# Grouped attention with weight tiles in six steps by twos and two units sooner, outputs ahead of the turned input, and the first slot in the scores' banks

**Trace summary.** How to read it: one execution, slowest core, us unless ns; L and a number is a source line. 1 busy time by engine, 2 the same in 40 slices (tenths; PEclk the granted TensorE clock), 3 DMA queues, 4 the chain that set the end, 5 groups by cost and what they waited for, 6 DMA issues and landing times. The chain is left out here.

```text
span 3317.4 us, 54068 instructions
## 1 busy us (share of the span) xinstructions
PE 2834.3 (85%) x20468; PEld 1995.4 (60%) x20468; DVE 2096.6 (63%) x3763; ACT 1114.1 (34%) x2348; POOL 452.7 (14%) x516
## 2 busy tenths in 40 slices
PE   7999999999975799967799999996668888846998
PEld 4666566566553777754455555554567777726664
DVE  5544544644528667644366776667478888946774
ACT  3333333343332223222245444444233223201222
POOL 0110111011012100000012122122122222200000
PEclk9999999999997899977899999998788888867999
DMA  6100100110015554371423333332600000026441
GB/s 233 44 32 12 43 32 12 43 39 36 6 40 172 159 141 136 99 229 41 144 98 131 131 122 103 119 107 76 189 19 23 18 18 18 24 88 191 167 141 49
DMA packets 103179, 292.17 MB, mean 88 GB/s; under 512 B 33481, under 2 KB 56681, under 8 KB 93457
## 3 DMA queue, kind: packets, MB, share of 16 engines
q1 hardware_dynamic: 75408, 220.09, 19.8%
q0 software_dynamic: 18704, 53.14, 5.4%
q10 hardware_dynamic: 8848, 16.10, 1.9%
HBM read 246.24 MB, written 43.04 MB: 87 GB/s over the span
## 5 line engine op out<-in xcount | busy, mean ns | idle before, releaser
L2074 PE MATMUL bank<-ffn_qT,ffn_wgu 128*128 128x112 bf16 x4096 | 245.9, 231 | 55.5 <-DVE ffn_gs L2257 46.1
L2074 PEld LDWEIGHTS bank<-ffn_qT,ffn_wgu 128*128 128x128 fp8e4 x4096 | 241.7, 109 | 61.8 <-issue 59.3
L1462 DVE TENSOR_REDUCE latent_nmax<-bank 112x1 f32<-112x487 f32 x128 | 85.2, 665 | 269.1 <-PE bank L1327 261.3
L1828 POOL TENSOR_SCALAR grouped_probs<-grouped_probs,grouped_rsum 112x375 f32<-112x375 f32 x256 | 149.4, 603 | 766.7 <-DVE grouped_rsum L1882 766.7
L1878 DVE TENSOR_REDUCE grouped_nmax<-bank 112x1 f32<-112x375 f32 x256 | 122.4, 541 | 129.5 <-PE bank L1705 127.7
L2204 POOL TENSOR_TENSOR ffn_h<-ffn_sl,ffn_us 128x448 f32<-128x448 f32 x64 | 138.9, 2171 | 405.4 <-ACTq L2159 219.1
L1288 PEld LDWEIGHTS bank<-latent_hT,latent_wq 128*128 128x128 f32 x1536 | 180.3, 195 | 9.5 <-issue 9.1
L1288 PE MATMUL bank<-latent_hT,latent_wq 128*128 128x112 f32 x1536 | 179.5, 278 | 0.0
L1251 POOL TENSOR_SCALAR latent_probs<-latent_probs,latent_rsum 112x487 f32<-112x487 f32 x128 | 88.0, 687 | 659.7 <-DVE latent_rsum L1467 659.7
L2158 ACT ACTIVATE ffn_sl<-ffn_gs,ffn_sgu 128x112 f32<-128x112 f32 x256 | 78.3, 376 | 290.9 <-DVEq L2259 290.8
L1792 ACT ACTIVATE grouped_probs<-bank,grouped_nmax 112x375 f32<-112x375 f32 x256 | 143.3, 572 | 91.1 <-DVE grouped_nmax L1878 91.1
(11 more groups left out here) (397 smaller groups left out, 5776.3 us busy)
## 6 DMA issues: line engine op xcount, KB each, us to landing
grouped_raw<-L_weights SPq DMA_DIRECT2D x24, 2048.0 KB, 8.1
points_spread<-numbers SPq DMA_DIRECT2D x32, 912.0 KB
codes<-grouped_code SPq DMA_DIRECT2D x24, 512.0 KB, 7.2
latent_hT<-ctxT SPq DMA_DIRECT2D x8, 1500.0 KB, 6.9
plain_ctxT<-ctxT POOLq DMA_DIRECT2D x8, 1500.0 KB, 17.8
plain_ctx<-ctx POOLq DMA_DIRECT2D x8, 1500.0 KB, 35.1
grouped_ctxT<-ctxT SPq DMA_DIRECT2D x8, 1500.0 KB, 8.0
latent_xy<-planes SPq DMA_DIRECT2D x8, 1024.0 KB, 8.5
```

The costliest lines, as they stand in the source:

```text
L1828: pool.tensor_scalar(pr[:, g % 2, j, :], pr[:, g % 2, j, :], rsum[:, g % 2, j:j + 1], 1.0, ALU.mult, ALU.mult)\
L2074: mm = pe.matmul(ahead.tile(t)[:, i * Q:(i + 1) * Q], wgu[:, u0 + f // 4, c:c + P], qT[:, k, :], start=(k == 0), stop=(k == KC - 1))
```

**Starting point.**

| what | value |
|---|---|
| median of 3 runs | 3325.47 us (3320.1 to 3327.86) |
| profiled execution's own time | 3318.99 us |
| span of the profile | 3317.4 us |
| PE, DVE, ACT, POOL busy in the span | 85%, 63%, 34%, 14% |
| first slot, 1581 to 1631 us: PE busy, DVE busy, granted clock | 42.53 us, 9.32 us, 0.89 |
| 1631 to 1663 us: the same | 22.09 us, 22.77 us, 0.74 |
| 1663 to 2254 us: the same | 546.72 us, 418.01 us, 0.99 |
| last slot, 2254 to 2338 us: the same | 54.96 us, 53.38 us, 0.84 |
| tail, 2338 to 2361 us: the same | 19.89 us, 13.53 us, 0.83 |

**Task.**

```python
def _L2_xattn_ref(query, key, value, Wq, Wk, Wv, Wo):     # 32 heads, 8 key heads, head size 32
    q = (query @ Wq).reshape(b, sq, 32, 32).transpose(0, 2, 1, 3)
    k = (key @ Wk).reshape(b, sk, 8, 32).transpose(0, 2, 1, 3)
    v = (value @ Wv).reshape(b, sk, 8, 32).transpose(0, 2, 1, 3)
    k, v = jnp.repeat(k, 4, axis=1), jnp.repeat(v, 4, axis=1)
    probs = jax.nn.softmax(jnp.einsum('bhqd,bhkd->bhqk', q, k) * scale, axis=-1)
    out = jnp.einsum('bhqk,bhkd->bhqd', probs, v).transpose(0, 2, 1, 3).reshape(b, sq, 1024)
    return out @ Wo
def quantize_weight(w):                                   # of the feed-forward behind it
    scale = jnp.maximum(jnp.max(jnp.abs(w), axis=-1, keepdims=True) / 7.0, 1e-08)
    return jnp.clip(jnp.round(w / scale), -8.0, 7.0) * scale
...
x = x + tanh(g_xattn[2]) * _L2_xattn_ref(_layernorm(x), ctx, ctx, ...)
```

**Patch.** The plan is rewritten. Weight tiles stand by twos in steps 0, 1, 3 and 4, one in step 6, three in step 7, and none in steps 2 and 5. They belong to units two further on, so that the first slot handles units 0 and 1, and the last slot only unit 23. An output "o" is now an item of the plan, ahead of the turned input in step 2. In the first slot the projections use banks 0 to 5. The loads, stores, measuring and scaling follow, the first square root stands ahead of the loop, and the numbering of the neighbours moves from step 64 to step 61 (with the load it needs). The functions for the engines take the step instead of the batch.

```diff
     HD, QUADS = 32, 8
     DKV = 256
     SCALE = float(HD) ** -0.5
-    N = B * QUADS
+    N, UNITS = B * QUADS, 3 * B
     BEGIN, END = -QUADS, N + 3
-    PLAN = [([("k0", 0)], ["w0"], [("k0", 1), "w1"]),
-            ([("y0", 0)], ["w2"], [("y0", 1)]),
-            ([("y1", 0)], ["w3"], [("y1", 1), "zT", "w4"]),
-            ([("k1", 0)], ["w5"], [("k1", 1)]),
-            ([("q0", 0)], ["w6"], [("q0", 1), "w7"]),
-            ([("q1", 0)], [], [("q1", 1), "w8"]),
-            ([("v0", 0), ("v0", 1)], ["w9"], ["qT", "w10"]),
-            ([("v1", 0), ("v1", 1)], ["w11"], [("v2", 0), ("v2", 1)])]
+    PLAN = [([("k0", 0)], ["w0"], [("k0", 1), "w1", "o"]),
+            ([("y0", 0)], ["w2"], [("y0", 1), "w3", "o"]),
+            ([("y1", 0)], [], [("y1", 1), "o", "zT"]),
+            ([("k1", 0)], ["w4"], [("k1", 1), "w5", "o"]),
+            ([("q0", 0)], ["w6"], [("q0", 1), "w7", "o"]),
+            ([("q1", 0)], [], [("q1", 1), "o"]),
+            ([("v0", 0), ("v0", 1)], ["qT"], ["w8", ("v1", 0), ("v1", 1), "o"]),
+            ([("v2", 0), ("v2", 1)], ["w9"], ["w10", "w11", "o"])]
     with ExitStack() as ctx:
         s_ = Scope(nc, ctx, "grouped")
         s_.sems += early.loaded.values()
...
         max_ready, exp_ready, sum_ready, probs_ready, pT_ready, last_ready, oT_ready, x_done = (
             s_.sem(n) for n in ("max_ready", "exp_ready", "sum_ready", "probs_ready", "pT_ready", "last_ready", "oT_ready", "x_done"))
-        def at(item, b):
-
+        def at(item, g):
+            b = g // QUADS
             name = item if isinstance(item, str) else item[0]
+            if name == "o":
+                return ("o", g - 1, 0) if 0 <= g - 1 < N else None
             if name[0] == "w":
                 i = int(name[1:])
-                return ("w", 3 * b + i // 4, i % 4) if 0 <= b < B else None
+                u = 3 * b + 2 + i // 4
+                return ("w", u, i % 4) if 0 <= u < UNITS else None
             n = b - 1 if name[0] == "y" else b + 1
             if not 0 <= n < B:
                 return None
             return (name, n, 0) if name in ("zT", "qT") else (name[0], n, int(name[1]))
-        def step(g):
-            return g // QUADS, PLAN[g % QUADS]
-
-        BANK = {"k": (6, 6), "y": (6, 6), "q": (6, 6), "v": (6, 6, 6)}
+        def bank(t, g):
+            kind, n, i = t
+            if kind == "w":
+                return 6 if (g % QUADS, i) == (7, 2) else 7
+            if g < 0:
+                return {"k": (0, 1), "q": (2, 3), "v": (4, 5, 4)}[kind][i]
+            return 6
         order = []
         for g in range(BEGIN, END):
-            b, (first, middle, last) = step(g)
+            first, middle, last = PLAN[g % QUADS]
             def uses(items):
                 for item in items:
-                    t = at(item, b)
+                    t = at(item, g)
                     if t is None or (not isinstance(item, str) and item[1] == 1):
                         continue
                     if t[0] == "zT":
                         order.extend([(("zT", t[1], i), 7 - i) for i in range(2)])
                     elif t[0] == "qT":
                         order.extend([(("qT", t[1], i), 6 + i) for i in range(2)])
+                    elif t[0] == "o":
+                        order.append((("o", g - 1), 5))
                     else:
-                        order.append((t, 7 if t[0] == "w" else BANK[t[0]][t[2]]))
+                        order.append((t, bank(t, g)))
             if 0 <= g < N:
                 order += [(("S", g, j), j) for j in range(4)]
...
             if 0 <= g - 1 < N:
                 order.append((("pT", g - 1, 2), 4))
             uses(last)
-            if 0 <= g - 1 < N:
-                order.append((("o", g - 1), 5))
         turns = Turns(banks, order, 1)
         block = ctx.enter_context(nc.Block())
...
             normal(0)
             context(0)
+            weights(0)
             for n in range(2):
                 sp.dma_start(x[:, n, :], x_in[n]).then_inc(x_loaded[n], 16)
-            context(1)
-            weights(0)
-            weights(1)
-            normal(1)
-            for b in range(B + 1):
+            for b in range(-1, B + 1):
                 if b + 2 < B:
-                    sp.wait_ge(turns.full(("v", b, 2)), turns.count(("v", b, 2), 0))
+                    if b >= 0:
+                        sp.wait_ge(turns.full(("v", b, 2)), turns.count(("v", b, 2), 0))
                     context(b + 2)
-                if b >= 1:
-                    coded(3 * b - 1)
-                if b < B:
-                    weights(3 * b + 2)
-                    coded(3 * b)
+                if 0 <= 3 * b + 1 < UNITS:
+                    coded(3 * b + 1)
+                if 0 <= 3 * b + 4 < UNITS:
+                    weights(3 * b + 4)
+                if 0 <= 3 * b + 2 < UNITS:
+                    coded(3 * b + 2)
+                if b == B - 1:
+                    sp.wait_ge(raw_free, UNITS)
+                    sp.dma_start(idx, nearest.rearrange("b p t k -> p b (t k)")).then_inc(idx_loaded, 16)
                 if b >= 1:
                     sp.wait_ge(x_done, b)
                     sp.dma_start(x_out[b - 1], x[:, (b - 1) % 2, :]).then_inc(x_stored[(b - 1) % 2], 16)
                     if b + 1 < B:
                         sp.wait_ge(x_stored[(b - 1) % 2], (b - 1) // 2 * 16 + 16)
                         sp.dma_start(x[:, (b + 1) % 2, :], x_in[b + 1]).then_inc(x_loaded[(b + 1) % 2], 16)
-                if b + 1 < B:
-                    weights(3 * b + 3)
-                if b < B:
-                    coded(3 * b + 1)
+                if 0 <= 3 * b + 5 < UNITS:
+                    weights(3 * b + 5)
+                if 0 <= 3 * b + 3 < UNITS:
+                    coded(3 * b + 3)
                 if b + 2 < B:
                     normal(b + 2)
-                if b + 1 < B:
-                    weights(3 * b + 4)
+                if 0 <= 3 * b + 6 < UNITS:
+                    weights(3 * b + 6)
                 if b == B - 1:
-                    sp.wait_ge(raw_free, 3 * B)
-                    sp.dma_start(idx, nearest.rearrange("b p t k -> p b (t k)")).then_inc(idx_loaded, 16)
                     sp.wait_ge(numbers_ready, 1)
                     for c in range(4):
                         sp.dma_start(numbers[:, :, :, 32 * c:32 * (c + 1)].rearrange("b w (o i) j -> i b w o j", o=4),
...
                 if h == 1:
                     mm.then_inc(turns.full(t), 1)
-            def do(items, b):
+            def do(items, g):
                 for item in items:
-                    t = at(item, b)
+                    t = at(item, g)
                     if t is None:
                         continue
                     kind, n, i = t
-                    if kind == "w":
+                    if kind == "o":
+                        output(n)
+                    elif kind == "w":
                         pe.wait_ge(rounded_ready, 4 * n + i + 1)
                         pe.wait_ge(turns.free(t), turns.count(t, 0))
                         o = turns.tile(t)[:].bitcast(BF16)
...
                 mm.then_inc(turns.full(t), 1)
             for g in range(BEGIN, END):
-                b, (first, middle, last) = step(g)
+                first, middle, last = PLAN[g % QUADS]
                 ahead = 0 <= g - 1 < N
                 if 0 <= g < N:
                     scored(g)
-                do(first, b)
+                do(first, g)
                 if ahead:
                     turned(g - 1, 0)
                     turned(g - 1, 1)
-                do(middle, b)
+                do(middle, g)
                 if ahead:
                     turned(g - 1, 2)
-                do(last, b)
-                if ahead:
-                    output(g - 1)
+                do(last, g)
         @block.scalar
         def _(act):
...
                 empty(("o", g), oT[:, n % 2, m, :], turns.tile(("o", g))[:, 0:Q])
                 act.drain().then_inc(oT_ready, 1)
+            norm.root(act, 0, 0)
             for g in range(BEGIN, END):
-                b, (first, middle, last) = step(g)
-                ahead = 0 <= g - 1 < N
+                first, middle, last = PLAN[g % QUADS]
+                b = g // QUADS
                 if 0 <= g < N:
                     exponents(g)
-                if g % QUADS == 1 and b + 1 < B:
+                if g % QUADS == 1 and 0 <= b and b + 1 < B:
                     norm.root(act, 0, b + 1)
-                do(first, b)
-                do(middle, b)
-                if ahead:
+                do(first, g)
+                do(middle, g)
+                if 0 <= g - 1 < N:
                     last_tile(g - 1)
-                do(last, b)
-                if ahead:
-                    output(g - 1)
+                do(last, g)
         @block.gpsimd
         def _(pool):
...
             dve.memset(scale[:], 1.0)
             dve.drain()
             for g in range(BEGIN, END):
```

(29 more changed lines are left out.)

**Predicted.** TensorE was taken to set the pace in the middle of the grouped attention. Gains of 26 us there and 9 us in last slot and tail, less 3 us in the first slot, gave 32 us, so 3293 us; range 3279 to 3311.

**After the run.** Slower: a run takes 0.82% more time than it did.

| | before | after |
|---|---|---|
| median of 5 runs | 3325.47 us (3320.1 to 3330.95) | 3349.51 us (3344.74 to 3366.85) |
| profiled execution | 3318.99 us | 3359.01 us |
| span of its profile | 3317.4 us | 3357.3 us |

The ratio is 1.0082, with a 95% interval of 1.005 to 1.0114: the change made the kernel about 24 us slower. The profiled execution of the changed kernel lies 10 us above its median.

A forecast was written before the change was run, and what follows sets the result against it.

The forecast's parts named there:

- VectorE scales in steps without tiles, so TensorE waits less: 26 us gained: Middle of the grouped attention: weight tiles kept out of the two steps where VectorE scales a unit; 26 us gained.
- The three sources of wait: TensorE, 1663 to 2254 us: weight tiles 25.6 us, turned queries 7.2, updated x 5.7; the new order can reach 38.5 us.
- The strongest way to the other side: Seven slots: VectorE, measuring beside two roundings, late 4 us in two steps each; 56 us against 41 gained, about 3340 us.
- Last slot and tail: Last slot 77 us instead of 84, as eight of twelve tiles leave; tail 2 us less without the numbering; 9 us gained.
- The price of 6.8 us for a step: Last slot: a step without tiles, measuring or scaling takes 6.8 us, read from scores at 2290.85 to those at 2297.62.
- First slot: Takes over eight tiles of 0.6 us and a 4 us scaling wait; about 7 us of waits go; 3 us lost.
- may hold up the next maxima: Last step of a slot, now with three tiles and a scaling, may delay the next maxima; no separate size given.

**Why the prediction was wrong.**

It said 3293 us, 32 us faster; measured were 3349.5 us, 24 us slower. Its terms one by one. The middle of the stage is told by six slots, one for each of six batches, of eight steps each.

- **"VectorE scales in steps without tiles, so TensorE waits less: 26 us gained": this step failed, and it is the cause of the result.** The prediction counted which items share a step and not the order of calls inside it, and the 26 us have no working behind them. The three sources of wait that it wanted to shrink (weight tiles, turned queries, updated x) took 35.7 us in six slots before, and 35.7 us after, now all of it for weight tiles. A fourth, for VectorE's copies of the turned probabilities, had no term and rose from 4.4 to 19.7 us. So waits went from 40.1 to 55.4 us, and the slots from 89.9 to 94.8 us each. The main cause is one scaling, that of the third step of a slot. It had stood ahead of VectorE's addition of the output projection to x, and filled a time in which VectorE has nothing to do until TensorE has finished that projection. The change put it behind. VectorE then idles 3.7 us, scales for 4.2 us, and is 2.8 us late for the next maxima, behind which stand the weight tile and the copies that TensorE needs. With that scaling alone moved back ahead of the addition, slots 1 to 6 took 91.0 us each and the kernel 3332.5 us, 17 us less. With all tiles, measuring and scaling in their old places (and with them the turned queries and the v projections), and the rest of the change kept, they took 89.7 us each and the kernel 3322.6 us, the same as before within the interval. With measuring and scaling cut to 64 of 1024 columns, the new plan took 85.6 us a slot, with its pairs of tiles in place. So it is VectorE's long work, and where it stands, that costs most of the time. That the pairs of tiles cost nothing at all is not shown.
- **No term for the clock.** The prediction's sum took the matmuls as unchanged. Of the 29.4 us lost in slots 1 to 6, about 14 are matmuls that ran slower: a half of the keys' projection took 5.19 us at a granted clock of 0.52, behind waits of 1.75 and 0.40 us, and 2.71 us at 1.00. The Trainium skill, page "TensorE: Matmul & The Clock Gate", section "What's actually happening", has the clock at one of two levels, 1.2 or 2.4 GHz. The two times, a factor of 1.9 apart, agree with that. When it falls is not the same in each slot: the fourth step took 11.9 us in one slot and 9.0 us in the next with nearly the same waits. In a second execution with the same order in these slots (with the numbering of the neighbours put back in the tail) the waits were again 55 us, and 6 us were slower matmuls instead of 14. With the one scaling moved back, TensorE was busy for 499.0 us in the six slots, against 498.1 before the change and 511.8 after it. So in these profiles the slower matmuls came with the lateness, and went with it.
- **The strongest way to the other side was named, and any slowdown given 5 chances in 100.** It was a VectorE late by 4 us in two steps of each slot, beside a measuring and two roundings, for 3340 us. The engine was right and the place was another. Behind the measuring, the maxima were late already before, and the interval ahead of them grew by only 0.9 us (14.4 to 15.3). The new lateness came behind the moved scaling, 2.8 us, and the slower clock on top. The 3340 us also rest on 41 us of gains set against 56 us of loss. The prediction's own terms add up to 32; with these the way would have given 3349 us. That this is the measured time is luck, as the lateness was of another size and in another place.
- **Last slot and tail: 9 us gained were predicted, 1.1 came.** The slot up to its last maxima became 1.6 us shorter (75.6 to 74.0) instead of 7, and the tail 0.4 us longer (29.7 to 30.1) instead of 2 shorter. Numbering the neighbours in the sixth step cost 7.8 us, and the prediction gave it no price there: VectorE is idle for some 5.4 us of such a step of 8.5, and the numbering takes about 12. Back in the tail, slot and tail took 96.4 instead of 104.1 us. The price of 6.8 us for a step was misread as well. That step still had a weight tile in it (turned at 2294.33 us), and it ran at a granted clock of 1.00. In the changed kernel the steps without a tile took 8.1 to 8.5 us, at a granted clock of 0.50 from 2331.3 to 2339.8 us, with TensorE busy for 6.0 of these 8.5 us.
- **First slot: 3 us lost were predicted, 3.8 came.** The wait for the first rounded tile was 4.5 us against the 4 predicted. But the first scores started only 0.9 us later, counted from the first matmul. Their maxima started another 3.0 us later, since VectorE was scaling the third unit, which had no term. So the size is near in part by luck.
- **The waits that the change aimed at did go, but waits for weight tiles took their place.** Those for the turned queries (6.2 us) and for x (5.7 us) are no longer among the waits. In the kernel with the old places the one for x was gone too, and the slots were 0.2 us shorter each.

VectorE's lateness hurts because of the order of its instructions. In the fourth step of that slot TensorE had turned the first probabilities by 1857.83 us. VectorE copied them only at 1860.09 us, behind the maxima (from 1857.02), a rounding (from 1858.85) and the reciprocal of the sums (1860.00) that stand ahead of the copy in the program. The Trainium skill, page "PSUM — Partial Sum Buffer", section "Engine vs sequencer instructions", says that the queues of ScalarE, VectorE and GpSimd are strictly first in, first out. The trace agrees.

What stays open: of the 4.9 us lost in each slot, 3.8 came back with the one scaling (3.2 to 3.5 of them in the third and fourth steps, whichever of the two executions it is compared with). The other 1.1 us are what is left of larger gains and losses, which no run took apart. With the scaling moved back, the third and sixth steps of a slot are 1.7 and 2.3 us shorter than before the change, while the seventh, eighth, first and second are together 4.8 us longer. The prediction had named a part of this, that the last step with its three tiles and a scaling "may hold up the next maxima", and gave it no price. The eighth step became 1.8 us longer, and with VectorE's long work cut 2.0 us shorter again. The seventh became 1.2 us longer and stayed so with the long work cut, so this part has another cause; that step also took over the second v projection from the eighth, and no run moved that alone.

**What to carry to other kernels.**

When work of an engine is moved, look at what stands right ahead of it in that engine's own order: long work that is ready belongs ahead of an instruction that waits for another engine, and not behind it. Here a scaling of 4.2 us cost nothing while it filled such a wait; behind it, it delayed the next maxima by 2.8 us. A price for a step that was read at full clock does not hold where the clock is lower, so read the granted clock beside it, and look whether the step really lacks what it is said to lack. Work that costs nothing in a tail should be moved only into a step with enough idle time for it.

**What the runs showed of the hardware.**

The granted clock of TensorE fell behind waits as short as 1.38 and 0.55 us, or 1.75 and 0.40 us, inside slots where TensorE was busy for 90% of the time (511.8 of 568.6 us). It did so in some slots and not in others at the same place: step 0 took between 9.0 and 10.7 us and step 3 between 9.0 and 12.1 us in slots 1 to 6 of the changed kernel. Two executions with the same order in these slots and the same waits (55.4 and 55.1 us) had TensorE busy for 511.8 and 504.0 us. With VectorE's long work cut, the granted clock stayed at 1.00 in these slots, and they agreed within 0.3 us.
